# Triangular inverses of a gated delta rule on 16x16 blocks, with a merge to 32, and a state update with shared k

## The diff under test

The substitution works on 16x16 blocks, one block on each of the 128 partitions, with 30 operations a group in place of 62, all on VectorE. The inverses go to DRAM and come back into two new tiles, DA (left blocks) and D1 (right blocks). A new merge makes 32x32 inverses: transpose (Sa), 64 matmuls of 16x16 (Sb, Sx, in four quarters that stand between longer products in the list), a negated copy (ScalarE), 64 more matmuls (Sc, Sy), and an addition on VectorE. The result, DB, is copied to U by four more transfers (PU). The merge from 32 to 64 is laid out anew: its first product has 32 matmuls as before, its second has 32 of 32 columns in place of 16 of 64. The state update takes k as it is, one matmul of 512 columns in place of four of 128 with k scaled for each head; y is weighted on VectorE instead (Rw, three of 128x512 a group), and ScalarE copies y only for the two chunks of the core's own tokens. Fillers go from 11 stages to 6. The lists of all five engines and the PSUM placement are new. In the diff, "..." stands where lines are left out.

```diff
-STEPS = 31
...
+STEPS = 15
...
-        T32, T64, U = sb("T32", [P, 2 * CW]), sb("T64", [P, 2 * CW]), two("U", NC * CW)
+        DA, TA, X16 = (sb(name, [P, CW]) for name in ("DA", "TA", "X16"))
+        D1 = sb("D1", [P, CW // 2])
+        DB, TD, T64, U = sb("DB", [P, CW]), sb("TD", [P, CW]), sb("T64", [64, 2 * CW]), two("U", NC * CW)
...
-            r, w = s // 2 + 1, STEPS - s
+            r, w = s + 1, STEPS - s
...
-                row = blkB[p][:, s:s + 1, s + 1:32].to_broadcast([P, r, w])
+                row = blkB[p][:, s:s + 1, s + 1:16].to_broadcast([P, r, w])
                 eng.tensor_tensor(t, col, row, ALU.mult).then_inc(sub.sem(n), 1)
             else:
-                u = blkU[p][:, 0:r, s + 1:32]
+                u = blkU[p][:, 0:r, s + 1:16]
...
-                    for q in range(2):
-                        sp.dma_start(blkB[p][64 * q:64 * q + 64], diag.rearrange("k r t -> k (r t)")).then_inc(C["dgr"].sem(n), 16)
+                    for a in range(2):
+                        k = slice(16 * a, 16 * a + 16)
+                        sp.dma_start(blkB[p][a::2], diag[:, k, k]).then_inc(C["dgr"].sem(n), 16)
...
                 def store_inverses(n, p, _):
                     wait(sp, C["sub"], n, 2 * STEPS)
-                    wait(sp, C["ur"], n - 1, 4)
-                    sp.dma_start(tri_d.rearrange("r p t -> p r t"), blkU[p]).then_inc(C["tuw"].sem(n), 16)
+                    wait(sp, C["da"], n - 1, 4)
+                    wait(sp, C["d1"], n - 1, 4)
+                    sp.dma_start(tri_d, blkU[p]).then_inc(C["tuw"].sem(n), 16)
 
                 def place_inverses(n, p, _):
                     wait(sp, C["tuw"], n, 1)
+                    wait(sp, C["dr"], n - 1, 1)
+                    wait(sp, C["dl"], n - 1, 1)
+                    if n == 0:
+                        sp.wait_ge(s_init, INIT)
+                    for b in range(4):
+                        src = tri_d.rearrange("(b u) r t -> b r u t", b=4)[b]
+                        sp.dma_start(DA[32 * b:32 * b + 16, :].rearrange("p (u t) -> p u t", t=16), src).then_inc(C["da"].sem(n), 16)
+                    for b in range(4):
+                        src = tri_d.rearrange("(b u a) r t -> a b r u t", a=2, b=4)[1, b]
+                        sp.dma_start(D1[32 * b + 16:32 * b + 32, :].rearrange("p (u t) -> p u t", t=16), src).then_inc(C["d1"].sem(n), 16)
+
+                def place_blocks(n, p, _):
+                    wait(sp, C["dl"], n, 1)
+                    wait(sp, C["dr"], n, 1)
                     wait(sp, C["y"], n - 2, NC)
-                    wait(sp, C["tt"], n - 2, 3)
                     if n == 0:
                         sp.wait_ge(s_zero, 1)
                     if n == 1:
                         sp.wait_ge(s_init, INIT)
                     for b in range(4):
                         dst = U[p][32 * b:32 * b + 32, :].rearrange("p (u t) -> p u t", t=P)[:, :, 32 * b:32 * b + 32]
-                        src = tri_d.rearrange("r (q b u) t -> b (r q) u t", b=4, q=2)[b]
-                        sp.dma_start(dst, src).then_inc(C["ur"].sem(n), 16)
+                        sp.dma_start(dst, DB[32 * b:32 * b + 32, :].rearrange("p (u t) -> p u t", t=32)).then_inc(C["ur"].sem(n), 16)
...
-                def k_scaled(n, p, c):
...
-                    k = Kn[n][:, c * P:(c + 1) * P].unsqueeze(1).to_broadcast([P, HG, P])
-                    pool.tensor_tensor(heads(Kh[p][c % 2]), k, each(wk[n][:, HG * c:HG * (c + 1)]), ALU.mult).then_inc(C["kh"].sem(n), 1)
...
+                def first_product(n, p, j):
+                    wait(pe, C["ta"], n, 1)
+                    if j == 0:
+                        wait_bank(pe, "Sb", 0, n)
+                    for u in quarter(j):
+                        for b in range(4):
+                            k = slice(32 * b, 32 * b + 16)
+                            mm = pe.matmul(bank("Sb", 0, n)[k, 16 * u:16 * u + 16], unit(BP[p][k], u, P, 32 * b + 16, 32 * b + 32),
+                                           unit(TA[k], u, 32, 0, 16), start=True, stop=True)
+                    mm.then_inc(C["m16"].sem(n), 1)
+
+                def second_product(n, p, j):
+                    wait(pe, C["da"], n, 4)
+                    wait(pe, C["x16"], n, 1)
+                    if j == 0:
+                        wait_bank(pe, "Sc", 0, n)
+                    z, d = bank("Sc", 0, n)[:, 0:CW // 2].rearrange("p (u t) -> p u t", u=UNITS), DA[:, :].rearrange("p (u t) -> p u t", u=UNITS)
+                    for u in quarter(j):
+                        for b in range(4):
+                            k = slice(32 * b, 32 * b + 16)
+                            mm = pe.matmul(z[32 * b:32 * b + 32, u], unit(X16[k], u, 32, 0, 32), d[k, u, 16:32], start=True, stop=True)
+                    mm.then_inc(C["z16"].sem(n), 1)
...
+                def lc(n, p, j):
+                    wait(pe, C["tt"], n, 1)
+                    if j == 0:
+                        wait_bank(pe, "Lc", 0, n)
+                    for u in half(j):
+                        for m in range(2):
+                            k = slice(64 * m, 64 * m + 32)
+                            mm = pe.matmul(bank("Lc", 0, n)[64 * m + 32:64 * m + 64, 32 * u:32 * u + 32], unit(BP[p][k], u, P, 64 * m + 32, 64 * m + 64),
+                                           unit(TD[k], u, 32, 0, 32), start=True, stop=True)
+                            if u == UNITS - 1:
                                 mm.then_inc(C["x32"].sem(n), 1)
 
-                def ld(n, p, _):
+                def ld(n, p, j):
                     wait(pe, C["xe32"], n, 2)
-                    wait_bank(pe, "Ld", 0, n)
-                    to = halves(bank("Ld", 0, n))
-                    for j in range(8):
-                        for c in range(2):
-                            mm = pe.matmul(to[c][:, j], unit(X32[c], j, 64, 0, 64), odd_blocks(U[p], 8 * c + j),
-                                           start=True, stop=True)
-                            if j == 7:
+                    if j == 0:
+                        wait_bank(pe, "Ld", 0, n)
+                    for u in half(j):
+                        for m in range(2):
+                            k = slice(64 * m + 32, 64 * m + 64)
+                            mm = pe.matmul(bank("Ld", 0, n)[64 * m:64 * m + 32, 32 * u:32 * u + 32], unit(X32[k], u, 32, 0, 32),
+                                           unit(DB[k], u, 32, 0, 32), start=True, stop=True)
...
-                    for h in range(HG):
-                        mm = pe.matmul(b[:, h * P:(h + 1) * P], Kh[p][c % 2][:, h * P:(h + 1) * P], RY[p][:, h * P:(h + 1) * P],
-                                       start=True, stop=True)
-                    mm.then_inc(C["su"].sem(n), 1)
+                    pe.matmul(bank("Rd", c, n)[:, :], Kn[n][:, c * P:(c + 1) * P], RW[p][:, :], start=True, stop=True).then_inc(C["su"].sem(n), 1)
...
+                def turned(n, p, c):
+                    wait(act, C["tt"], n, 1)
+                    wait(act, C["x64"], n - 1, 2)
+                    if n == 0:
+                        act.wait_ge(s_init, INIT)
+                    k = slice(32 * c, 32 * c + 32)
+                    t64, td = (t[k, :].rearrange("p (u t) -> p u t", u=UNITS) for t in (T64, TD))
+                    act.copy(t64[:, :, 32 * c:32 * c + 32], td).then_inc(C["tc"].sem(n), 1)
+
+                def first_product(n, p, _):
+                    wait(act, C["m16"], n, 4)
+                    wait(act, C["z16"], n - 1, 4)
+                    if n == 0:
+                        act.wait_ge(s_init, INIT)
+                    x, z = (t.rearrange("p (u t) -> p u t", u=UNITS) for t in (X16[:, :], bank("Sb", 0, n)[:, 0:CW // 2]))
+                    act.mul(x[:, :, 0:16], z, -1.0).then_inc(C["x16"].sem(n), 1)
+
+                def left_half(n, p, _):
+                    wait(act, C["da"], n, 4)
+                    wait(act, C["z32"], n - 1, 2)
+                    wait(act, C["ur"], n - 1, 4)
+                    act.copy(*(t[:, :].rearrange("p (u t) -> p u t", u=UNITS)[:, :, 0:16] for t in (DB, DA))).then_inc(C["dl"].sem(n), 1)
...
+                def turn_blocks(n, p, _):
+                    wait(dve, C["da"], n, 4)
+                    wait(dve, C["m16"], n - 1, 4)
+                    dve.transpose(TA[:, :], DA[:, :]).then_inc(C["ta"].sem(n), 1)
+
+                def right_half(n, p, _):
+                    wait(dve, C["z16"], n, 4)
+                    wait(dve, C["d1"], n, 4)
+                    wait(dve, C["z32"], n - 1, 2)
+                    wait(dve, C["ur"], n - 1, 4)
+                    d, r, z = (t.rearrange("p (u t) -> p u t", u=UNITS) for t in (DB[:, :], D1[:, :], bank("Sc", 0, n)[:, 0:CW // 2]))
+                    dve.tensor_tensor(d[:, :, 16:32], r, z, ALU.add).then_inc(C["dr"].sem(n), 1)
+
                 def lt(n, p, _):
-                    wait(dve, C["ur"], n, 4)
-                    wait(dve, C["tc"], n - 1, 1)
```

(71 more changed lines are left out.)

195 lines of the change are left out of this document (76 added, 119 removed).

## The program it belongs to

```python
q, k, v = split(silu(causal_dwconv(xn @ qkv_w.T)))   # k and v: 4 heads, repeated to 16
q = l2norm(q) * DK ** -0.5;  k = l2norm(k)
alpha = exp(log_sigmoid(xn @ gk_w.T) / 16);  beta = sigmoid(xn @ b_w.T)
def step(S, (q_t, k_t, v_t, a_t, b_t)):
    S = S * a_t
    delta = (v_t - k_t @ S) * b_t
    S = S + outer(k_t, delta)
    return S, q_t @ S
o = scan(step, 0, ...)
s = (rmsnorm(o) * out_norm_w * silu(xn @ g_w.T)) @ o_w.T
out = x + s * silu(ternary_ffn(xn))
```

## Where the time went without the edit

| what | before |
|---|---|
| time, median of 2 runs | 227.8 us (227.47 to 228.13) |
| profiled execution: its own time, span of its slowest core | 227.43 us, 225.6 us |
| spans of the eight cores | 221.5 to 225.6 us |
| PE busy, PEld busy | 190.6 us (84%), 137.1 us (61%) |
| DVE busy | 174.6 us (77%), 499 instructions |
| ACT busy | 138.6 us (61%) |
| POOL busy | 76.9 us (34%), 145 instructions |
| DMA | 18.19 MB, 32643 packets |

### Profiler output for the unedited kernel

How to read it: one execution, slowest core, us unless ns; L and a number is a source line. 1 busy time by engine, 2 the same in 40 slices (tenths; PEclk the granted TensorE clock), 3 DMA queues, 4 the chain that set the end, 5 groups by cost and what they waited for, 6 DMA issues and landing times.

```text
span 225.6 us, 4627 instructions; the slowest of 8 cores (221.5 to 225.6 us)
## 1 busy us (share of the span) xinstructions
PE 190.6 (84%) x1570; PEld 137.1 (61%) x1570; DVE 174.6 (77%) x499; ACT 138.6 (61%) x309; POOL 76.9 (34%) x145
## 2 busy tenths in 40 slices
PE   7969977897976979798588998588889799999972
PEld 2427745584653556565374594186768497888951
DVE  5439968989987898984998979998986976478332
ACT  2079988995665876785697365429537374643720
POOL 7174235340106788018887010700003703020110
PEclk9999979999999999999999999969999999999999
DMA  6998003360158360368800354000122200000221
GB/s 130 275 306 274 9 19 101 53 188 1 18 135 226 55 188 1 49 177 158 172 10 3 55 115 67 0 3 0 19 48 32 96 3 0 0 3 15 79 96 46
DMA packets 32643, 18.19 MB, mean 81 GB/s; under 512 B 26924, under 2 KB 28780, under 8 KB 32620
## 3 DMA queue, kind: packets, MB, share of 16 engines
q1 hardware_dynamic: 32620, 17.90, 32.1%
HBM read 15.43 MB, written 2.46 MB: 79 GB/s over the span
## 4 chain that ended last, share of the span: by engine, by line
PE 30%; DVE 13%; issue 10%; ACT 7%; DMA 3%; POOL 2%; SPq 1%; POOLq 1%; DVEq 0%; ACTq 0%
PE bank L700 5%; PE bank L623 3%; PE bank L709 3%; PE bank L688 3%; DVE cacc L1005 3%; PE bank L728 3%; PE bank L655 2%; DMA blkB<-diag 2%; PE bank L718 2%; PE bank L562 2%; PE bank L668 2%; DMA diag<-BP 2%; PE bank L680 2%; DVE outs L1113 1%; PE bank L614 1%
## 5 line engine op out<-in xcount | busy, mean ns | idle before, releaser
L1005 DVE SCALAR_TENSOR_TENSOR cacc<-bank,cwt,cacc 128x256 f32<-128x256 f32 (+3 forms) x56 | 32.9, 593 | 9.1 <-ACT cacc L824 8.4
L551 PE MATMUL bank<-xnT,wt 128*128 128x259 f32 (+1 forms) x96 | 32.8, 467 | 1.0 <-DVE xnT L1192 0.9
L462 POOL TENSOR_TENSOR cacc<-cacc,last_tap 128x256 f32<-128x256 f32 x16 | 11.6, 725 | 51.0 <-DVE cacc L1005 51.0
L551 PEld LDWEIGHTS bank<-xnT,wt 128*128 128x128 f32 x96 | 16.8, 191 | 7.9 <-issue 6.7
L562 PE MATMUL bank<-wg,xnT 128*128 128x512 f32 x32 | 15.2, 606 | 3.0 <-DMA wg<-in_wgate 1.8
L484 POOL TENSOR_TENSOR fo<-fx,nhalf 128x8 f32<-128x8 f32 x4 | 6.6, 1647 | 27.0 <-DVE fx L1105 26.9
L623 PE MATMUL bank<-wot,outs 128*128 128x256 f32 x64 | 15.1, 384 | 0.0
L908 ACT ACTIVATE w<-bank,rk 128x512 f32<-128x512 f32 x8 | 5.5, 690 | 15.0 <-PE bank L700 14.9
L1098 DVE SCALAR_TENSOR_TENSOR outs<-outs,eG,bank 128x128 f32<-128x128 f32 x32 | 9.0, 344 | 6.9 <-ACT outs L924 4.1
L824 ACT ACTIVATE cacc<-bank,cwt 128x256 f32<-128x256 f32 (+1 forms) x24 | 13.1, 545 | 2.0 <-PE bank L551 1.6
L623 PEld LDWEIGHTS bank<-wot,outs 128*128 128x128 f32 x64 | 11.8, 190 | 2.6 <-issue 0.9
(11 more groups left out here) (218 smaller groups left out, 499.0 us busy)
## 6 DMA issues: line engine op xcount, KB each, us to landing
wt<-in_wa SPq DMA_DIRECT2D x4, 512.0 KB, 5.8
wg<-in_wgate SPq DMA_DIRECT2D x4, 512.0 KB, 6.5
wot<-in_wo SPq DMA_DIRECT2D x4, 512.0 KB, 3.3
wt<-in_wa SPq DMA_DIRECT2D x4, 256.0 KB, 4.6
diag<-BP SPq DMA_DIRECT2D x16, 64.0 KB, 2.2
blkB<-diag SPq DMA_DIRECT2D x4, 256.0 KB, 4.0
c<-diag SPq DMA_DIRECT2D x4, 256.0 KB, 4.1
U<-tri_d SPq DMA_DIRECT2D x16, 64.0 KB, 2.4
```

The lines of the kernel that those rows point to most:

```text
L462: pool.tensor_tensor(a, a, last_tap[t % 2][:, :], ALU.add).then_inc(C["tapped"].sem(n), 1)
L551: mm = pe.matmul(bank("P", t, n)[:, 0:SEQ - lo], wt[:, t, kk, :], xnT[:, kk, lo:SEQ], start=(kk == 0), stop=(kk == KD - 1))
L1005: dve.scalar_tensor_tensor(a, b, cwt[:, n, t, 3 - d:4 - d], a, ALU.mult, ALU.add).then_inc(C["conv"].sem(n), 1)
```

## Measured

The kernel now needs 2.6% less time.

The kernel took 223.03 us in the median (219.52 to 223.75, 11 runs) against 227.29 us before (226.16 to 229.81, 10 runs); the ratio is 0.974 with a 95% interval of 0.9685 to 0.9794.

A forecast was written before the change was run, and what follows sets the result against it. VectorE was taken to bound the kernel up to about 180 us, TensorE alone behind that. Of 14 us off VectorE, 7 us should reach the end, less perhaps 1.5 us lost to TensorE: 222 us, 8 in 10 between 215 and 230.

The forecast's parts named there:

- VectorE as the limit before: Up to about 180 us VectorE was taken as the fullest engine, 18.6 of 20 us busy from 140 to 160.
- half of VectorE's relief reaching the end: Of the 14 us taken off VectorE, 7 us should shorten the whole kernel.
- VectorE's busy time: Over the kernel, VectorE 14 us lighter: substitution 22 us lighter, weighted copies 8.3 us added.
- The substitution was sized well: On VectorE, 120 shorter operations at some 207 ns, 25 us, in place of 184 operations taking 46.8 us.
- about as many: On VectorE, the number of transposes was to stay about as before.
- TensorE's busy time: Over the kernel, TensorE 8 us fuller: merge adds 12.5 us, second product of next merge falls, fillers save 2.5 us.
- The second product of the merge to 64: On TensorE, the second product of the 32 to 64 merge was to fall from 5.2 us to about 3.1.
- The state update was taken as neutral: On TensorE the state update was to stay the same; its weighted copies put 8.3 us onto VectorE.
- 1.5 us of the added work: In the tail, perhaps 1.5 us of VectorE's passed-on relief was to be lost to TensorE.
- The other way that was named: In-order TensorE is the true limit, passes cost 8 us in full, longer chain stalls it: 233 us; over 2% slower 0.18.
- the second trip through DRAM and the new products would give most of the shorter substitution back: Per group, substitution falls from about 16 us to 6, but a second DRAM trip and two products return most.
- TensorE alone sets the end: Behind about 180 us TensorE alone was taken as the limit, 20.0 of 20 us busy from 180 to 200.

## Review

### Why the prediction's number held and its mechanism only in part

The prediction was 222 us as the likeliest case; 223.03 us was measured, 0.974 of the kernel before. That the number came so close was partly luck: two terms were set too low and nearly cancelled. It had VectorE as the limit before, relieved by 14 us, TensorE fuller by 8 us, and half of VectorE's relief reaching the end.

**The main cause.** The gain of 5.9 us is less idle time on TensorE: 35.0 us before, 20.3 us after, against 9.2 us more work on it. Three parts of the change make it together: the shorter substitution, the new lists and the state update with shared k. With the substitution shortened and no merge added, but the old lists and the old state update, the kernel stood at 0.993 of before (1.5 us gained). With the new lists as well it stood at 0.975 (4.2 us more), with the shared k too at 0.956 (4.4 us more), and the merge matmuls gave 0.0185 (4.2 us) back, which leaves 0.974. The shared k put into the old lists alone made the kernel slower, 253.49 us. The step of the new lists holds more than the order: all of the substitution on VectorE in place of a part on GpSimd, fewer fillers, the new placing in PSUM, the new layout of the merge to 64, and the copies and transfers of the merge to 32; these were not separated. (The intervals behind the 4.4 us touch; those of 0.993 and 0.975, and of 0.956 and 0.974, stand apart.) In the new lists VectorE's lighter load is a condition: with operations repeated until VectorE was busy for 176.5 us the kernel took 239.03 us, 16.5 us more than after the change and slower than before it.

**VectorE's busy time.** 14 us less was forecast, 18.9 us measured (174.6 to 155.7). The substitution was sized well: 207 ns an operation was said, and 202 to 206 ns on average were measured, 24.5 us in all against 25. The weighted copies came as sized, 0.69 us each, 8.3 us. The rest of the difference lies in the other rows: the transposes had 11.9 us before (L1051, L1052, L1054 and L1060) and 8.4 us after (L1087, L1102, L1110), where "about as many" was said, and in an operation of 128x8 that took 2.7 us for four before, one of them 2.19 us beside GpSimd's scaling of k, and 0.7 us after.

**TensorE's busy time.** 8 us more was forecast, 9.2 measured. The merge was 12.5 by the forecast and 11.0 us in the trace. The second product of the merge to 64 was to fall from 5.2 to 3.1 us and takes 4.8; its first product, left out of the forecast, rose from 3.1 to 4.8. The state update, said to stay the same, went from 13.2 to 14.2 us. Fillers gave 1.0 us (5.6 to 4.6), not 2.5, and the projections took 35.4 us in place of 32.8, part of which is the clock: the kernel after ran its slowest core at 0.966 of the full TensorE clock, the kernel before at 0.984.

**The step that failed: "VectorE is the fullest" as the limit, and half of its relief reaching the end.** The forecast read the limit off the busy share, 18.6 of 20 us. Cutting 34 us of VectorE's work with the lists kept gave 1.5 us, a twentieth and not a half; from 60 to 80 us VectorE went from 16.89 to 8.25 busy us and TensorE only from 16.59 to 17.35. The other way, 20.8 us put onto VectorE in the new lists cost 16.5 us, four fifths, of which 12.1 us are idle time of TensorE and 4.2 us longer busy time for the same matmuls. So no one share holds for all lists. The likely reason, argued and not shown, is that lists written for one set of durations leave holes where work is taken away and push all that stands behind where work is added. The two runs differ in the lists and in the direction, and which of the two makes the difference was not separated. The Trainium skill, "Perfetto Trace Analysis", § Identifying the Most-Contended Engine, takes occupancy as the measure for the Vector engine and the busy share of the weight loads as a measure for TensorE, and says to improve the engine with the highest occupancy first. In the kernel before these were 77% and 61%. By that rule cutting VectorE's substitution there should have shown at the end; the run disagrees, and the measurement decides. The same page, § Optimization Strategy, says to look at the gaps of the engine that matters and who ends them, and the traces bear it out in part: TensorE's gaps are 35.0 us in the kernel before, 33.5 with the substitution cut in the old lists, 20.3 after the change and 32.4 with VectorE's load put back. The rest of each span is TensorE's busy time (190.6, 190.4, 199.8 and 204.0 us), which has to be counted with them.

**The state update was taken as neutral**, 8.3 us onto VectorE and nothing for it. With the scaled k put back the kernel was 5.5 us slower (226.62 us). This was among the largest parts that the forecast had missed, though its size is uncertain: in that run VectorE's busy time fell by 3.5 us and not by the 8.3 us of the copies, as its operations beside GpSimd's scaling took longer (one of 15 elements 0.96 us in place of 0.18), and part of the 5.5 us may be that. That it also acts through a shorter path between y and the next state (one engine in place of two) is argued and was not separated from the 4.3 us of ScalarE and 12.1 us of GpSimd work that it saves.

**What TensorE gives back.** 1.5 us of the added work was to be lost; 4.2 us were measured with the 128 small matmuls of each group left out. The cost of the merge and the gain of the lists and the state update were both set too low; the two errors nearly cancelled, and the time came out 1 us from the forecast. The other way that was named, added passes paid in full and a longer chain that stalls TensorE, up to 233 us, came in a small part: TensorE waits 4.6 us at the first product of the merge. That the second trip through DRAM and the new products would give most of the shorter substitution back held for the last group: its substitution ends 15.8 us earlier and its merge to 64 starts 6.9 us earlier, so 8.9 us are given back.

**What the tail shows.** That TensorE alone sets the end agrees with the traces. It was full from 180 to 200 us before and is full from 160 to 200 us after.

### What to carry to other kernels

A high busy share on an engine in a kernel with fixed in-order lists is no proof that its work sets the time: add up the idle time of the engine that closes the kernel (span less busy) and see what ends it. A shorter stage was worth little here in the old lists (1.5 us for 34 us of work) and VectorE's load was worth a lot in the new ones (16.5 us for 20.8 us), so price a change to a stage and the new order together, and don't carry a share measured in one set of lists, or by adding work, over to another. Compare TensorE's busy time too: for the same matmuls it differed by up to 4 us between runs with different clocks. When two stages trade work between engines, measure the part that was taken as neutral too: here it was among the largest. When work is put back on another engine, look at whether it slows the engine that it was taken from.

### What the runs showed of the hardware

The time of small f32 matmuls depends on how many parts of the array they go round, and not on their size alone. The 16x16 passes that go round four parts took 10.5 ns each (5.4 us for 512), the 32x32 passes that go round two took 18.8 ns (4.8 us for 256), and the old 32-column passes on 128 rows that went round four column groups took 12.1 ns (3.1 us for 256). The new layout, with fewer rows and the same columns but two parts in place of four, was thus slower by half. Size counts as well: the 64x64 passes of the kernel after, which go round two, took 36 ns (4.6 us for 128). No run changed the number of parts alone. The Trainium skill, "TensorEngine Tiling (Array Packing)", § Key Properties, says that different tiles can work in parallel, and these rates agree in direction. Its § Instruction Overhead puts some 60 cycles on each small matmul; at the full 2.4 GHz that is an estimate of 25 ns. A 16x16 matmul of two passes took 21 ns here, less than that, so neighbours overlap; one of 32x32 took 38 ns.

A small VectorE operation that nothing near depends on cost about half of its shown length: the dependent ones of the substitution measure about 205 ns, and independent ones put between them, shown at 198 to 208 ns, raised the engine's busy time by 0.10 us each (6.1 us for 60) and 0.12 us each (20.8 us for 180).

Some VectorE operations took far longer beside GpSimd's scaling of k (128x512 f32, 1.04 us). With it put back in the new lists a VectorE operation of 15 elements took 0.96 us in place of 0.18, and in the kernel before one of 8 elements took 2.19 us, where the other three took 0.16 to 0.17. Not all of them did: four of 128x128 that read PSUM took 1.13 us together beside it, their usual time. The one of 2.19 us:

```profile
174.36 2.19 DVE L1105 SCALAR_TENSOR_TENSOR fx<-so,eq 128x8 f32<-128x8 f32 x1
174.49 1.03 POOL L496 TENSOR_TENSOR Kh<-raws,wk 128x512 f32<-128x512 f32 x1
175.49 1.03 POOL L496 TENSOR_TENSOR Kh<-ffn_low,wk 128x512 f32<-128x512 f32 x1
```

The granted TensorE clock fell behind a pause at the start. In the kernel before, TensorE was busy for 5.12 of 6 us from 8 to 14 us and the clock from 14 to 20 us was 1.00. In the kernel after it was busy for 2.54 of 6 us there, and from 14 to 20 us the clock was 0.52, close to the lower of its two levels (1.2 of 2.4 GHz). With x copied earlier the pause came 6 us later and the 0.50 came 6 us later too, and from 26 to 40 us the clock was still 0.77, where the kernel after had 1.00. These are the two rows of the kernel after:

```profile
8.00:14.00 6.00, 2.54 (x15) 1.44 (x13) 2.41 (x5) 2.11 (x2) 0.61 (x2) 1.00 0.97 279
14.00:20.00 6.00, 4.74 (x7) 2.15 (x8) 0.17 (x1) 3.37 (x7) 4.66 (x5) 0.52 0.97 325
```

Among the cores of the kernel after, with the same program, the shortest span has the highest clock (213.0 us at 0.989) and the longest the lowest (220.1 us at 0.966). The clock is not all of it: two cores at 0.976 and 0.977 took 216.5 and 220.0 us.
